# A decoder's second cross-attention: the context as values and as weights, in pairs of tiles

**Profile.** The page is one execution under the profiler, slowest core; times in us unless marked ns, Lnnn a source line. Parts: engine busy times, 40 slices in busy tenths (PEclk is TensorE's granted clock), DMA queues, the critical chain, the costliest instruction groups (busy, mean ns, idle before and its releaser), DMA issues. The chain is left out here.

```text
span 2220.4 us, 25544 instructions
## 1 busy us (share of the span) xinstructions
PE 1966.5 (89%) x8988; PEld 1385.5 (62%) x8988; DVE 1299.6 (59%) x2215; ACT 771.3 (35%) x1379; POOL 288.8 (13%) x280
## 2 busy tenths in 40 slices
PE   7999979999999737998899994999948886999997
PEld 5888944555554434667777772455536664888786
DVE  5445275888886334664533374677755895354453
ACT  4544314666667312223111111544411331222221
POOL 4101000000000100003610041453420000000000
PEclk9999955999999878997999996999978997999999
DMA  6213141334331031003822122000002450000000
GB/s 197 81 56 96 39 58 20 40 48 51 40 40 21 7 97 45 0 0 103 281 82 63 55 70 90 1 1 1 0 8 78 154 166 23 1 10 0 9 10 10
DMA packets 74773, 119.43 MB, mean 54 GB/s; under 512 B 9675, under 2 KB 55435, under 8 KB 74635
## 3 DMA queue, kind: packets, MB, share of 16 engines
q1 hardware_dynamic: 55979, 81.92, 15.3%
q0 software_dynamic: 13072, 31.00, 4.5%
q10 hardware_dynamic: 5616, 5.11, 0.7%
HBM read 90.06 MB, written 27.43 MB: 53 GB/s over the span
## 5 line engine op out<-in xcount | busy, mean ns | idle before, releaser
L530 DVE TENSOR_REDUCE at_mx<-at_s 128x1 f32<-128x512 f32 x512 | 320.6, 682 | 74.0 <-PE at_s L437 73.9
L515 ACT ACTIVATE at_prob<-at_s 128x512 f32<-128x512 f32 x512 | 268.1, 604 | 168.3 <-PE at_s L446 168.1
L2105 PE MATMUL i_hb<-i_h,mlp_w 128*128 128x512 f32 x1280 | 302.9, 399 | 2.3 <-DVE i_h L2215 2.3
L2105 PEld LDWEIGHTS i_hb<-i_h,mlp_w 128*128 128x128 f32 x1280 | 240.4, 190 | 63.8 <-DVE i_full L2237 5.7
L437 PE MATMUL at_s<-at_ks,at_qs 66*128 66x512 f32 x512 | 220.9, 447 | 12.6 <-DMA at_qs<-at_zero 12.6
L446 PE MATMUL at_s<-at_qs,at_ks 66*128 66x512 f32 x512 | 222.6, 442 | 3.1 <-ACT at_prob L515 3.1
L1763 PE MATMUL g_ch<-g_ws,g_hT 128*128 128x512 f32 (+1 forms) x448 | 185.7, 555 | 4.4 <-DVE g_qk L1882 3.2
L446 PEld LDWEIGHTS at_s<-at_qs,at_ks 66*128 66x128 f32 x512 | 101.5, 200 | 112.4 <-ACT at_prob L515 71.2
L183 PE MATMUL qkv_hb<-qkv_xs,qkv_w 128*128 128x512 f32 x576 | 136.0, 396 | 15.2 <-DVE qkv_w L256 13.0
L470 PE MATMUL at_pv<-at_prob,V 128*17 128x512 f32 x1024 | 142.1, 630 | 0.0
L437 PEld LDWEIGHTS at_s<-at_ks,at_qs 66*128 66x128 f32 x512 | 107.1, 210 | 45.1 <-issue 12.8
(11 more groups left out here) (299 smaller groups left out, 2965.0 us busy)
## 6 DMA issues: line engine op xcount, KB each, us to landing
h_share<-in_mlp_shares_dram SPq DMA_DIRECT2D x16, 704.0 KB, 4.0
scr_qk<-qkv_parts SPq DMA_DIRECT2D x16, 512.0 KB, 2.8
at_qs<-scr_qk SPq DMA_DIRECT2D x64, 128.0 KB
at_ks<-scr_qk SPq DMA_DIRECT2D x64, 128.0 KB
f_egu<-in_w_gu_dram SPq DMA_DIRECT2D x8, 704.0 KB
qkv_w<-in_w_dram POOLq DMA_DIRECT2D x5, 1024.0 KB, 6.2
X<-in_w_dram SPq DMA_DIRECT2D x5, 1024.0 KB, 6.1
scr_slots_x<-f_zeros SPq DMA_DIRECT2D x39, 128.0 KB, 1.9
```

The source lines that it names most:

```text
L515: act.activation(prob[:, kt % PB, j], s2[:, n % 3], ACT.Exp, scale=float(HD) ** -0.5)\
L530: dve.reduce_max(mx[:, i % SB, u // 2, u % 2:u % 2 + 1], s1[:, n % 3], AX.X).then_inc(s1_done, 1)
L2105: mm = pe.matmul(out, read(lhsT(part)), read(rhs(part)), start=k == 0 and part == 0, stop=k == last and part == 1)
```

**Old kernel.**

| what | value |
|---|---|
| median of 3 executions | 2221.48 us (2209.52 to 2222.58) |
| profiled execution, its own time | 2222.01 us |
| its span | 2220.4 us |
| mean granted TensorE clock | 0.928 of full |
| TensorE busy | 1966.5 us, 89% |
| VectorE busy | 1299.6 us, 59% |
| ScalarE busy | 771.3 us, 35% |
| GpSimd busy | 288.8 us, 13% |
| second cross-attention: first instruction of its preparation | 1651.2 us |
| MLP: fold of the bits begins; flag written | 1860.09 us; 1864.73 us |

**Reference program.**

```python
def _L1_xattn_ref(query, key, value, w_concat):
    q, k, v = _split_heads(query), _split_heads(key), _split_heads(value)
    scores = jnp.einsum('bhqd,bhkd->bhqk', q, k) / math.sqrt(d_k)
    attn = jax.nn.softmax(scores, axis=-1)
    ctx = jnp.einsum('bhqk,bhkd->bhqd', attn, v)
    x = ctx.transpose(0, 2, 1, 3).reshape(B, S, H * dk)
    return x @ w_concat.T
...
x = _layernorm(x + _L1_attn_ref(...), axis=-1)
x = _layernorm(x + _L1_xattn_ref(x, ctx_1024, ctx_1024, L1_xattn_w_concat), axis=-1)
x = _layernorm(x + _L1_ffn_ref(x, ...), axis=-1)
```

**Change tried.** The second cross-attention gets a function of its own, and no longer has a preparation block. During the delta rule, GpSimd zeroes two small tiles, and the queue of SyncE loads the context into them: as keys (heads on the diagonal, four heads to 308 columns) and as values (16 columns for each head, in 11 blocks of 128 columns). The main block works in pairs of tiles: the values serve as PE weights, and the probabilities of two tiles stream as 256 columns. The result is turned already (head elements on partitions), is copied to SBUF, and is multiplied by the output weights, two products for each tile. The order of the work is unrolled. The union of the MLP's weight bits moves into the first cross-attention, with its fold to one number at that stage's end.

```diff
 def cross_attention(nc, glob, w, scr):      # first cross-attention only
...
+                for n in range(NT):
+                    if n >= 2:
+                        sp.wait_ge(s["share_done"], n - 1)
+                    sp.dma_start(share[:, n % 2], w["mlp_shares"][n]).then_inc(share_ready[n % 2], 16)
...
-                        if not first:
-
-                            dve.wait_ge(share_ready[st % 2], 16 * (g * GT // 2 + st // 2 + 1))
-                            dve.tensor_tensor(bits, bits, share[:, st % 2].bitcast(U32), ALU.bitwise_or)\
-                               .then_inc(s["share_done"], 1)
-
+                        dve.wait_ge(share_ready[st % 2], 16 * (g * GT // 2 + st // 2 + 1))
+                        dve.tensor_tensor(bits[:], bits[:], share[:, st % 2].bitcast(U32), ALU.bitwise_or)\
+                           .then_inc(s["share_done"], 1)
+
+                        if is_last(g) and st == GT - 1:
+                            low_bits()
...
+def context_sources(nc, c, glob):
+    glob["h_keys"] = c.sb("h_keys", [P, B, KD, 4 * S])
+    glob["h_vals"] = c.sb("h_vals", [P, B, VS, P])
+    glob["h_wc"] = c.sb("h_wc", [P, KD, D])
...
+def load_context(sp, glob, w, zeroed, keys_loaded, vals_loaded):
+    keys, vals = glob["h_keys"], glob["h_vals"]
+    sp.dma_start(glob["h_wc"][:], w["WcT"].rearrange("(k p) n -> p k n", p=P)).then_inc(keys_loaded, 16)
+    sp.wait_ge(zeroed, 1)
+    for h in range(NH):
+        r0, c0 = (h % 8) * HD, (h % 4) * S
+        sp.dma_start(keys[r0:r0 + HD, :, h // 8, c0:c0 + S],
+                     w["ctxT"][h * HD:(h + 1) * HD].rearrange("r (b s) -> r b s", b=B)).then_inc(keys_loaded, 16)
...
+            sp.dma_start(vals[row - blk * P:end - blk * P, :, blk + half, (h % 8) * HD:(h % 8 + 1) * HD],
+                         w["ctx"][:, row - h * S:end - h * S, h * HD:(h + 1) * HD].rearrange("b s d -> s b d"))\
+                .then_inc(vals_loaded, 16)
...
+def context_attention(nc, glob, w):
...
+        sc = c.ps("h_sc", [P, 4, 512])
+        tb = c.ps("h_tb", [P, 2, 512])
+        ob = c.ps("h_ob", [P, KD, 2 * P])
+        acc = c.ps("h_acc", [P, 2, D])
...
+                def scores(n):
+                    m = n // 2
+                    pe.wait_ge(s["tb_done"], use["x", m] + 1)
+                    if n:
+                        pe.wait_ge(s["d_ready"], n)
+                    for a in range(4):
+                        rows = slice(64 * (a % 2), 64 * (a % 2) + 64)
+                        mm = pe.matmul(sc[:, a, 0:4 * S], xT[rows, m % 2, a // 2, n % 2 * P:n % 2 * P + P],
+                                       keys[rows, n // (NT // B), a // 2], start=True, stop=True)
+                    mm.then_inc(s["s_ready"], 1)
...
+                def values(m, part):
+                    if part == 0:
+                        pe.wait_ge(s["tb_done"], use["q2", 2 * m + 1] + 1)
+                        if m:
+                            pe.wait_ge(s["o_done"], m)
+                    for v in range(8) if part == 0 else range(8, VS):
...
+                        mm = pe.matmul(ob[:, half], vals[0:rows, m // (NM // B), v], pT[0:rows, m % 2, blk],
+                                       start=v in (0, 5), stop=v in (4, VS - 1))
...
+                def project(m):
+                    pe.wait_ge(s["o_done"], m + 1)
+                    if m:
+                        pe.wait_ge(s["acc_done"], m)
+                    for st in range(2):
+                        for k in range(KD):
+                            mm = pe.matmul(acc[:, st], oT[:, k, st * P:st * P + P], wc[:, k],
+                                           start=k == 0, stop=k == KD - 1)
+                    mm.then_inc(s["acc_ready"], 1)
+
+                turn_x(0)
+                scores(0)
+                for n in range(NT):
+                    m = n // 2 - 1
+                    if n + 1 < NT:
+                        scores(n + 1)
+                    if m >= 0:
+                        values(m, n % 2)
+                    turn(n, 0)
+                    turn(n, 1)
+                    if m >= 0 and n % 2:
+                        project(m)
+                    turn(n, 2)
+                    if ("x", n // 2 + 1) in use and n % 2 == 0:
+                        turn_x(n // 2 + 1)
...
+            # ScalarE
+                copy_x(0)
+                exps(0)
+                for n in range(NT):
+                    if n % 2 and n >= 3:
+                        copy_out(n // 2 - 1)
+                    for q in range(3):
+                        copy_probabilities(n, q)
+                    if n % 2 == 0 and n // 2 + 1 < NM:
+                        copy_x(n // 2 + 1)
+                    if n + 1 < NT:
+                        exps(n + 1)
...
+            # VectorE
+                shift(0)
+                for n in range(NT):
+                    norm(n)
+                    if n + 1 < NT:
+                        shift(n + 1)
+                    m = n // 2 - 2
+                    if m >= 0:
+                        if n % 2 == 0:
+                            residual(m)
+                        else:
+                            residual_norm(m)
...
 def delta_rule(nc, glob, w):
...
+                load_context(sp, glob, w, s["h_zeroed"], s["h_keys_loaded"], s["h_vals_loaded"])
...
+                pool.memset(glob["h_keys"][:], 0.0)
+                pool.memset(glob["h_vals"][:], 0.0).then_inc(s["h_zeroed"], 1)
...
 def gated_mlp(nc, glob, w, y):
...
-                n = WCH
-                while n % 2 == 0:
-                    n //= 2
-                    dve.tensor_tensor(bits[:, 0:n], bits[:, 0:n], bits[:, n:2 * n], ALU.bitwise_or)
-                    dve.drain()
...
-                dve.tensor_copy(lowf[:], low[:]).then_inc(s["low_ready"], 1)
```

More of the change, by code:

```diff
@@ L33 @@
 FB = -(-FL // P)
+VS = FB + 1
 E, F = 8, 352
@@ L721, in cross_attention @@
             d = Ctx(nc, inner, c)
-            cT = d.sb(tag + "_cT", [P, KD, BS])
+            cT = d.sb("e_cT", [P, KD, BS])
             loaded, kv_ready, kv_done, m_ready, m_done, o_ready, o_done, stored, back, zeroed = d.sems(
-                *[tag + "p_" + n for n in ("loaded", "kv_ready", "kv_done", "m_ready", "m_done", "o_ready",
+                *["ep_" + n for n in ("loaded", "kv_ready", "kv_done", "m_ready", "m_done", "o_ready",
                                            "o_done", "stored", "back", "zeroed")])
[L726 to L795, removed]
-                            for k in range(KD):
[L797 to L839, removed]
@@ new lines, in cross_attention, with head @@
+            wk = d.sb("e_wk", [P, KD, D])
+            wv = d.sb("e_wv", [P, KD, D])
+            wq = d.sb("e_wq", [P, KH, D])
+            wo = d.sb("e_wo", [P, KH, D])
+            kvT = d.sb("e_kvT", [P, 2, KD, BS])
+            vstage = d.sb("e_vstage", [S, B, NH, D])
+            kvb = d.ps("e_kvb", [P, 2, 512])
+            mb = d.ps("e_mb", [P, 2, 512])
+            vb = d.ps("e_vb", [P, 4, 512])
+            def head(rt, half):
+                return 8 * (rt // 4) + rt % 4 + 4 * half
@@ new lines, in cross_attention, with _ @@
+            with nc.Block() as block:
+                @block.sync
+                def _(sp):
+                    c.clear_others(sp)
+                    sp.dma_start(cT[:], w["ctxT"].rearrange("(k p) n -> p k n", p=P)).then_inc(loaded, 16)
+                    for dst, name in ((wk, "WkT"), (wv, "WvT"), (wq, "WqR"), (wo, "WoR")):
+                        sp.dma_start(dst[:], w[name].rearrange("(k p) n -> p k n", p=P)).then_inc(loaded, 16)
+                    sp.wait_ge(o_done, 2 * KH)
+                    sp.dma_start(scr["vals"].rearrange("b (h s) d -> s b h d", s=S), vstage[:])\
+                      .then_inc(stored, 16)
+                    sp.wait_ge(stored, 16)
+                    for b in range(B):
+                        sp.dma_start(vals[:, b, 0:FB - 1], scr["vals"][b, 0:(FB - 1) * P]
+                                     .rearrange("(k p) d -> p k d", p=P)).then_inc(back, 16)
+                        sp.dma_start(vals[0:LAST, b, FB - 1], scr["vals"][b, (FB - 1) * P:FL])\
+                          .then_inc(back, 16)
+                    sp.wait_ge(back, 64)
+                @block.tensor
+                def _(pe):
+                    pe.wait_ge(loaded, 80)
+                    for kv, wt in enumerate((wk, wv)):
+                        for mt in range(KD):
+                            for k in range(KD):
+                                mm = pe.matmul(kvb[:, kv, mt * BS:(mt + 1) * BS], wt[:, k, mt * P:mt * P + P],
+                                               cT[:, k], start=k == 0, stop=k == KD - 1)
+                        mm.then_inc(kv_ready, 1)
+                    pe.wait_ge(kv_done, 2)
+                    for rt in range(KH):
+                        for half in range(2):
+                            rows = slice(64 * half, 64 * half + 64)
+                            tile = head(rt, half) // 8
```

(117 more changed lines are left out.)

161 lines of the change are left out of this document (138 added, 23 removed).

**Outcome.** Faster: a run takes 2.7% less time than it did.

The changed kernel takes 2154.5 us (median, 2152.64 to 2156.32) against 2222.03 us before (2209.52 to 2224.82); the ratio is 0.9728, with a 95% interval of 0.9693 to 0.9763 (the two medians alone give 0.9696). In this document medians are over all executions, and ratios and their intervals over the fast ones alone, those within 1.5% of the fastest of the same kernel. Not all of that is the change's: code that it does not touch also ran shorter. The self-attention's last score products start at 737.8 us in the profile of before and at 724.7 us after, and over all eight profiles of this study, whatever the kernel, they start at 724 to 725, at 738 or at 757 to 758 us.

What follows compares the result with a forecast made beforehand. It took the preparation as wholly on the path and the tile loop as bound by VectorE, TensorE close behind; savings of 36 + 11 + 3.5 - 3 = 47.5 us gave 2174 us, range 2156 to 2194 us.

Steps and rivals of the forecast that it cites:

- Preparation: Before the second cross-attention's first scores: 38.9 us with no tile advancing shrinks to 3 us, 36 us saved, all on the path.
- Tile loop: Second cross-attention's loop over query tiles: from about 9.4 to 8.7 us a tile, 11 us saved over the stage.
- the chain over transposes, output products and exponential: In the second cross-attention's loop: keeps TensorE (7.6 us) and VectorE (8 us) from running full, so 8.7 us a tile.
- VectorE's own work: In the second cross-attention's loop: VectorE loses the 1.61 us union and would need about 8 us a tile.
- Fold of the weight bits: At the MLP's start: the fold of the bits mostly goes, 3 to 4 us saved.
- Union in the first cross-attention: 16 unions, 26 us of VectorE against 16.6 us of waiting; TensorE sets the pace, cost 3 us, 9 at most.
- The sum: Whole kernel: 36 + 11 + 3.5 - 3 = 47.5 us saved.
- The base: Whole kernel before the change: 2221.48 us, the time from which the forecast saving of 47.5 us was taken.

**Why the prediction was right, and where it was wrong.**

The main cause of the measured time is that the preparation of the second cross-attention no longer stands between the delta rule and the first scores. The stretch from the delta rule's last product to the first score product fell from 76.7 to 38.6 us, 38.1 us of the 49.9 us that the change's own stretches save. With the old preparation put back alone, that stretch took 75.7 us again. 23.9 us of it come from loading the context under the delta rule (with the loads alone put in front again it took 62.5 us); the other 14.2 us are what was saved with the loads in front and the value products gone.

The prediction was faster, 2174 us, with a range from 2156 to 2194 us; the median was 2154.5 us, just below the range, and the ratio to before 0.9728 (0.9693 to 0.9763). Term by term:

- Preparation, 36 us forecast: 38.1 us. Right, and by the mechanism named.
- Tile loop, 11 us forecast, from 9.4 to 8.7 us a tile: 16.4 us, from 9.5 to 8.4 us (142.8 and 126.4 us over 15 periods). The sum had kept 2.28 us for a tile's score products. They took 1.31 us at the full clock, since pairs of products on the two 64-row halves overlap. With all of them on one half (a kernel that leaves out half of the scores) they took 2.34 us and the loop 131.4 us, 11.4 us less than before. So the term was mis-sized mainly by the overlap; that the rest meets 11 us so closely is in part luck, as in that one run the clock fell in fewer tiles. The Trainium skill, TensorEngine Tiling (Array Packing), section Overview, states up to twice the rate for contractions of at most 64; this trace has 2.34 / 1.31 = 1.8. That loop's limit was forecast as the chain over transposes, output products and exponential, and this is right only in part. At the full clock a pair of tiles took 15.98 us, 8.0 us a tile, which is what was forecast for VectorE's own work; with the output products issued behind the last transposes it took 15.77 us, so the chain's order cost little. What the forecast left out is TensorE's clock: in four of the five pairs behind the first six tiles the granted clock fell during the output products (they took up to 3.56 us, at 0.54, in place of 1.89 us, at 1.00), VectorE waited up to 2.90 us for the exponential in place of 1.21 us, and the pair took 17.5 to 17.7 us.
- Fold of the weight bits, 3 to 4 us forecast: the MLP starts 4.0 us sooner after the last write of X (13.8 to 9.8 us). But the end of the stage was missing from the sum, which put the cost of the last pair at nothing: all value products of the last pair (5.02 us), their copy and the output products (1.99 us) come after the last transposes, and from the last scores to the last write of X it is 5.3 us more, 3.8 of them behind those transposes. The two together cost 1.3 us where 3.5 us were to be saved. This is the step that failed.
- Union in the first cross-attention, 3 us forecast, 9 at most: the stretch grew by 3.8 us, of which the runs tie less than half to the union. The whole stretch was 379.4 us in a kernel without the union there and 376.3 us in one with it. The stage's tile loop, from first to last score product, took 162.4 and 162.6 us in the two kernels without the union there and 163.8 to 164.1 us in the six with it: 26 us of unions cost 1.2 to 1.7 us. VectorE's wait for the exponentials in that stage fell from 16.6 to 2.0 us, and the rest went into its other idle time (VectorE was busy 105.9 of 163.9 us there before).
- The sum, 47.5 us forecast: 38.1 + 16.4 - 1.3 - 3.8 + 0.5 = 49.9 us. Two errors of about 5 us, in the loop and at the end, cancel; that is luck.
- The base, 2221.48 us, was taken as what the unchanged stages need. They did not repeat: 13.1 us of the 66.1 us between the two spans lie in the self-attention and 3.1 us in the delta rule's products, 16.2 us in all. The delta rule's products spread over 239.0 to 239.1 us in five profiles and 242.1 to 242.7 us in three, the kernel before among them; nor does the self-attention sort by kernel. Without those 16.2 us the time would lie inside the range, at about 2171 us; with them it fell just below. The base itself moves: in two later comparisons the kernel before had medians of 2212.86 us (19 executions) and 2210.72 us (13), and a quickest of 2204.0 us. That is 51.4 us above the changed kernel's quickest, 2152.64 us, and close to the 49.9 us; so the 67.5 us between the two medians above say too much of the change.

The self-attention's difference stands in the granted clock of one stretch, and with the old preparation put back also of the 60 us behind it (0.85, against 1.00 in the other two kernels). The windows view (stretch: length, busy us of PE, PEld, DVE, ACT and POOL, granted clock, DMA share, GB/s) of the kernel before, the changed one, and the one with the old preparation put back:

```profile
350.00:410.00 60.00, 60.00 (x240) 30.25 (x238) 39.04 (x66) 32.90 (x61) 0.00 (x0) 0.72 0.29 37
```

```profile
350.00:410.00 60.00, 60.00 (x314) 30.78 (x314) 50.11 (x88) 40.08 (x78) 0.00 (x0) 0.96 0.29 40
```

```profile
350.00:410.00 60.00, 60.00 (x179) 28.38 (x178) 30.82 (x50) 25.67 (x43) 0.00 (x0) 0.50 0.17 25
```

The code in that stretch is the same, TensorE has work in all of it, and the granted clock is 0.72, 0.96 and 0.50. What decides how long it stays at half there is open; it was not tried.

**What to carry to other kernels.**

Between two stages, ask which loads and which products of the next stage depend on nothing that the stage before makes: here 38 us of 50 came from that, and none of it from a faster tile. A union, or any work for an idle engine, costs what it adds to the ring that sets the pace (the chain of waits from one engine to the next that comes round with every tile or pair) and not what it lasts: 16 unions of 1.6 us were worth 6.8 us in one loop, 12.2 us in another and 1.2 to 1.7 us in a third. When a wait shrinks after a reordering, compare the granted clock of the two stretches first: of the 2.90 us that VectorE waited here, 1.21 us were left where the clock was full. When a loop is deepened to pairs, count the last pair, which nothing covers; and before a change is credited with a difference, compare the stretches that it doesn't touch.

**What the runs showed of the hardware that was not expected.**

- Score products of 64 rows, on alternating halves of the rows, took 1.31 us for eight of 308 columns at the full clock; on one half alone 2.34 us.
- TensorE stood at half its clock for the first 16 us of the new loop (granted 0.50 from 1639.6 to 1656 us), where a group of scores took 2.43 us. Right after the old preparation's products the first group took 1.31 us, but the clock then fell too: 0.57 from 1708.9 to 1725 us, when TensorE was busy 9.67 of 16.1 us. In the self-attention of that execution it stayed at 0.50 through 60 us (350 to 410 us) in which TensorE was busy without a gap in the records. The Trainium skill, TensorE: Matmul & The Clock Gate, part 1, states that the granted clock has two levels, 1.2 and 2.4 GHz; windows of 0.50 and of 1.00 (470 to 530 us, before and after) agree, and those between would hold both.
- The clock also fell inside the loop, and what TensorE did just before does not tell the two cases apart. The output products of a pair took 1.89 us at a granted clock of 1.00 (1745.4 to 1747.4 us) and 3.56 us at 0.54 (1692.5 to 1696.2 us); in both tiles TensorE had waited 2.03 us for the normalised probabilities and was busy 1.97 of the 4.0 us before, with 1.00 granted. Why it fell in one and not in the other is open.
